# Row maxima in two bf16 parts, expert picks from the logits, mask sums on GpSimd, attention rounds written out

## The diff under test

The maxima are split into two bf16 parts; the second is the difference from the first, rounded to bf16, and the third part and its row of the contraction are gone. The router takes the eight largest logits in place of the eight largest probabilities, marks the picks on the logits, exponentiates the shifted logits and the shifted top eight in one instruction, and no longer divides by the sum of all 64; that sum only multiplies the 1e-9 of the denominator. The pieces of this chain are spread over steps (0,11) to (1,2). The sum of the masks of a batch moves from VectorE to three bf16 additions on GpSimd, behind the norm of batch `t+1`, and VectorE waits for it before it overwrites the mask. All ten rounds are written out on every engine. The diff, cut to its core:

```diff
-KM = KT + 3
-NR = 14
+KM = KT + 2
+NR = 11
+UNPICKED, TAKEN = -3.0e38, 3.0e38
...
         nm = sb("nm", [P, 2, UNITS])
-        mp = sb("mp", [UNITS, 3, P], BF16)
-        mrest = sb("mrest", [UNITS, P])
+        mp = sb("mp", [UNITS, 2, P], BF16)
...
-        logit = sb("logit", [P, QT, E])
-        lmax = sb("lmax", [P, QT])
+        logit = sb("logit", [P, QT, E + 2])
         lsum = sb("lsum", [P, QT])
-        lrec = sb("lrec", [P, QT])
-        prob = sb("prob", [P, QT, E + 2])
+        prob = sb("prob", [P, QT, E + 8])
         top = sb("top", [P, QT, 8])
         repl = sb("repl", [P, QT, E + 2])
         M = sb("M", [P, QT, E], BF16)
         Macc = sb("Macc", [P, E], BF16)
-        mnew = sb("mnew", [P, E])
+        mnew = sb("mnew", [P, 3, E], BF16)
         gsum = sb("gsum", [P, QT])
...
-            def seq(t, par):
+            for t in range(B + 2):
                 for g in range(GROUPS):
-                    step(t, g, par)
-            seq(0, 0)
-            seq(1, 1)
-            seq(2, 0)
-            with eng.Fori(1, 3) as i:
-                seq(i * 2 + 1, 1)
-                seq(i * 2 + 2, 0)
-            for t in range(7, B + 2):
-                seq(t, t % 2)
+                    step(t, g, t % 2)
...
                     if u == 8 and has(t, g, "Xprev"):
                         pe.wait_ge(o_copied, pn + 1)
                         if has(t, g, "Mprev"):
-                            pe.wait_ge(mp_chain, 3 * mn + 2)
+                            pe.wait_ge(rows_ready, mn + 1)
...
                             act.activation(Z2[:, b], z2c[:], ACT.Copy).then_inc(z2c_ready, 1)
                         if (g, u) == (0, 13):
                             act.wait_ge(shifted_ready, b + 1)
-                            act.activation(prob[:, :, 0:E], logit[:], ACT.Exp).then_inc(prob_exp, 1)
+                            act.activation(prob[:], prob[:], ACT.Exp).then_inc(prob_exp, 1)
...
+            def sum_masks(b):
+                if isinstance(b, int) and b == 0:
+                    pool.wait_ge(mask_cleared, 1).then_inc(pool_passed, 1)
+                else:
+                    pool.wait_ge(mask_ready, b).then_inc(pool_passed, 1)
+                    pool.wait_ge(rank_done, b).then_inc(pool_passed, 1)
+                pool.tensor_tensor(mnew[:, 0:2, :], M[:, 0:2, :], M[:, 2:4, :], ALU.add).then_inc(t_chain2, 1)
+                pool.wait_ge(t_chain2, 2 * b + 1).then_inc(pool_passed, 1)
+                pool.tensor_tensor(mnew[:, 2, :], mnew[:, 0, :], mnew[:, 1, :], ALU.add).then_inc(t_chain2, 1)
+                pool.wait_ge(t_chain2, 2 * b + 2).then_inc(pool_passed, 1)
+                pool.tensor_tensor(Macc[:], Macc[:], mnew[:, 2, :], ALU.add).then_inc(macc_ready, 1)
...
                 if g == 0:
                     if F:
                         norm(t + 1)
+                    if routed:
+                        sum_masks(t - 2)
                     if earlier and routed_to_slots(t - 3):
                         scatter(t - 3, 1 - par, 19, 24)
                 if g == 1:
...
                 dve.tensor_copy(mp[:, 0, :], src).then_inc(mp_chain, 1)
-                dve.wait_ge(mp_chain, 3 * n + 1)
-                dve.tensor_tensor(mrest[:], src, mp[:, 0, :], ALU.subtract).then_inc(mp_chain, 1)
-                dve.wait_ge(mp_chain, 3 * n + 2)
-                dve.tensor_copy(mp[:, 1, :], mrest[:]).then_inc(mp_chain, 1)
-                dve.wait_ge(mp_chain, 3 * n + 3)
-                dve.tensor_tensor(mp[:, 2, :], mrest[:], mp[:, 1, :], ALU.subtract).then_inc(rows_ready, 1)
+                dve.wait_ge(mp_chain, n + 1)
+                dve.tensor_tensor(mp[:, 1, :], src, mp[:, 0, :], ALU.subtract).then_inc(rows_ready, 1)
...
                     b = t - 2
                     if has(t, g, "R"):
-                        if (g, u) == (0, 2):
-
-                            dve.tensor_reduce(mnew[:], M[:].rearrange("p q e -> p e q"), AX.X, ALU.add
-                                              ).then_inc(t_chain2, 1)
-                            dve.wait_ge(t_chain2, b + 1)
-                            dve.tensor_tensor(Macc[:], Macc[:], mnew[:], ALU.add).then_inc(macc_ready, 1)
                         if (g, u) == (0, 11):
                             dve.wait_ge(logit_done, b + 1)
-                            dve.tensor_tensor(logit[:], psC[:, 0:QT * E].rearrange("p (q e) -> p q e", q=QT),
+                            dve.tensor_tensor(logit[:, :, 0:E], psC[:, 0:QT * E].rearrange("p (q e) -> p q e", q=QT),
                                               rbias[:].unsqueeze(1).to_broadcast([P, QT, E]), ALU.add
                                               ).then_inc(r_chain, 1)
-                            dve.wait_ge(r_chain, r_count(b, 1))
-                            dve.tensor_reduce(lmax[:], logit[:], AX.X, ALU.max).then_inc(r_chain, 1)
-                            dve.wait_ge(r_chain, r_count(b, 2))
-                            dve.tensor_tensor(logit[:], logit[:], lmax[:].unsqueeze(2).to_broadcast([P, QT, E]),
+                            dve.wait_ge(r_chain, r_count(b, 1)).then_inc(dve_passed, 1)
+                            for q in range(QT):
+                                last = dve.max(top[:, q, :], logit[:, q, 0:E])
+                            last.then_inc(r_chain, 1)
+                        if (g, u) == (0, 12):
+                            dve.wait_ge(r_chain, r_count(b, 2)).then_inc(dve_passed, 1)
+                            first = top[:, :, 0:1]
+                            dve.tensor_tensor(prob[:, :, E:E + 8], top[:], first.to_broadcast([P, QT, 8]), ALU.subtract)
+                            dve.tensor_tensor(prob[:, :, 0:E], logit[:, :, 0:E], first.to_broadcast([P, QT, E]),
                                               ALU.subtract).then_inc(shifted_ready, 1)
-                        if (g, u) == (0, 15):
+                            dve.wait_ge(shifted_ready, b + 1).then_inc(dve_passed, 1)
+                            dve.memset(top[:, :, TOPK:8], UNPICKED).then_inc(r_chain, 1)
+                        if (g, u) == (0, 13):
+                            dve.wait_ge(r_chain, r_count(b, 3)).then_inc(dve_passed, 1)
+                            for q in range(QT):
+                                last = dve.match_replace(repl[:, q, :], top[:, q, :], logit[:, q, :], TAKEN)
+                            last.then_inc(r_chain, 1)
+                        if (g, u) == (0, 14):
+                            dve.wait_ge(r_chain, r_count(b, 4))
+                            dve.wait_ge(macc_ready, b + 1)
+                            dve.tensor_tensor(M[:], repl[:, :, 0:E], logit[:, :, 0:E], ALU.not_equal
+                                              ).then_inc(mask_ready, 1)
+                        if (g, u) == (1, 0):
                             dve.wait_ge(prob_exp, b + 1)
-                            pr = prob[:, :, 0:E]
-                            dve.tensor_reduce(lsum[:], pr, AX.X, ALU.add).then_inc(r_chain, 1)
-                            dve.wait_ge(r_chain, r_count(b, 3))
-                            dve.reciprocal(lrec[:], lsum[:]).then_inc(r_chain, 1)
-                            dve.wait_ge(r_chain, r_count(b, 4))
-                            dve.tensor_tensor(pr, pr, lrec[:].unsqueeze(2).to_broadcast([P, QT, E]), ALU.mult
-                                              ).then_inc(r_chain, 1)
-                            dve.wait_ge(r_chain, r_count(b, 5)).then_inc(dve_passed, 1)
-                            for q in range(QT):
-                                last = dve.max(top[:, q, :], prob[:, q, 0:E])
-                            last.then_inc(r_chain, 1)
+                            dve.tensor_reduce(lsum[:], prob[:, :, 0:E], AX.X, ALU.add)
+                            dve.tensor_reduce(gsum[:], prob[:, :, E:E + TOPK], AX.X, ALU.add).then_inc(r_chain, 1)
+                        if (g, u) == (1, 1):
+                            dve.wait_ge(r_chain, r_count(b, 5))
+                            dve.scalar_tensor_tensor(out=gsum[:], in0=lsum[:], scalar=1e-9, in1=gsum[:],
+                                                     op0=ALU.mult, op1=ALU.add).then_inc(r_chain, 1)
                             dve.wait_ge(r_chain, r_count(b, 6))
-                            dve.tensor_reduce(gsum[:], top[:, :, 0:TOPK], AX.X, ALU.add)
-
-                            dve.memset(top[:, :, TOPK:8], -1.0).then_inc(r_chain, 1)
-                            dve.wait_ge(r_chain, r_count(b, 7)).then_inc(dve_passed, 1)
-                            for q in range(QT):
-                                last = dve.match_replace(repl[:, q, :], top[:, q, :], prob[:, q, :], -2.0)
-                            last.then_inc(r_chain, 1)
-                            dve.wait_ge(r_chain, r_count(b, 8))
-                            dve.tensor_tensor(M[:], repl[:, :, 0:E], pr, ALU.not_equal).then_inc(mask_ready, 1)
-                        if (g, u) == (1, 1):
```

(26 more changed lines are left out.)

## The program it belongs to

```python
def _L0_attn_ref(x, ...):
    ...
    a1 = jax.nn.softmax(jnp.einsum('bhqd,bhkd->bhqk', q1, k1) / scale, axis=-1)
    a2 = jax.nn.softmax(jnp.einsum('bhqd,bhkd->bhqk', q2, k2) / scale, axis=-1)
    ...
    attn = a1 - lam.reshape(1, H, 1, 1) * a2
    o = jnp.einsum('bhqk,bhkd->bhqd', attn, v)
    ...

def _L0_ffn_ref(x, ...):
    ...
    router_logits = jnp.einsum('bsd,ed->bse', x, router_w) + bias
    ...
    router_probs = jax.nn.softmax(router_logits, axis=-1)
    topk_p, topk_i = jax.lax.top_k(router_probs, K)
    topk_p = topk_p / (jnp.sum(topk_p, axis=-1, keepdims=True) + 1e-09)
    ...
    slot = pos - group_starts          # how many earlier tokens picked this expert
    valid = slot < C
```

## The kernel as it stood

| what | value |
|---|---|
| median of three | 1511.38 us |
| profiled execution, its own time | 1512.99 us |
| its span | 1511.2 us |
| busy: TensorE, VectorE, ScalarE, GpSimd | 1328.3, 1040.2, 696.0, 525.4 us |
| row maxima of a score tile (L1231) | 680 ns each, 512 of them |
| `lmax` (L1304), `lrec` (L1313), `Macc` (L1297) on VectorE | 420, 179, 272 ns each |
| longest idle time of VectorE while it waited for scores, 560 to 960 us | 7.2 us |

### One profiled run, no edit

The page is one execution under the profiler, slowest core; times in us unless marked ns, Lnnn a source line. Parts: engine busy times, 40 slices in busy tenths (PEclk is TensorE's granted clock), DMA queues, the critical chain, the costliest instruction groups (busy, mean ns, idle before and its releaser), DMA issues. The chain is left out here.

```text
span 1511.2 us, 27943 instructions
## 1 busy us (share of the span) xinstructions
PE 1328.3 (88%) x8640; PEld 820.0 (54%) x8640; DVE 1040.2 (69%) x2326; ACT 696.0 (46%) x1330; POOL 525.4 (35%) x583
## 2 busy tenths in 40 slices
PE   6999999999964889888897889787689999999990
PEld 5999999999951323333332333222456655544440
DVE  6566666666643778989886898695447775577773
ACT  3433343334422567767675767456234444322220
POOL 2221122111212222476755575434000000177775
PEclk9999999999985899999998999899799999999995
DMA  7950000000006436172634354300068888667897
GB/s 220 405 219 1 0 0 0 0 0 0 1 3 125 86 55 110 30 140 58 115 86 75 74 85 95 53 10 5 1 241 286 285 284 284 220 196 197 198 175 64
DMA packets 100606, 169.25 MB, mean 112 GB/s; under 512 B 20851, under 2 KB 62202, under 8 KB 97306
## 3 DMA queue, kind: packets, MB, share of 16 engines
q1 hardware_dynamic: 91290, 152.47, 36.3%
q0 software_dynamic: 9216, 15.58, 6.5%
HBM read 96.10 MB, written 75.10 MB: 113 GB/s over the span
## 5 line engine op out<-in xcount | busy, mean ns | idle before, releaser
L1231 DVE TENSOR_REDUCE nm<-ps_m 128x1 f32<-128x512 f32 x512 | 324.6, 680 | 72.7 <-PE ps_m L767 71.3
L976 ACT ACTIVATE ex<-ps_e 128x512 f32<-128x512 f32 x512 | 289.3, 597 | 145.8 <-PE ps_e L782 143.0
L767 PE MATMUL ps_m<-stack 96*128 96x512 bf16 x512 | 203.3, 403 | 64.7 <-DVE nm L1231 35.7
L1781 POOL DMA_INDIRECT got<-expert_out,idx x144 | 141.3, 981 | 277.1 <-DMA expert_out<-yt 233.6
L782 PE MATMUL ps_e<-stack 99*128 99x512 bf16 x512 | 198.2, 389 | 9.7 <-ACT ex L976 6.7
L209 PE MATMUL y<-conv_w,X 128*128 (+1 forms) x1536 | 183.3, 277 | 0.0
L209 PE MATMUL y<-conv_w,hidden 128*128 (+1 forms) x1536 | 182.0, 275 | 0.0
L209 PEld LDWEIGHTS y<-conv_w,X 128*128 128x128 f32 x1536 | 178.0, 194 | 0.0
L209 PEld LDWEIGHTS y<-conv_w,hidden 128*128 128x128 f32 x1536 | 176.6, 192 | 0.0
L767 PEld LDWEIGHTS ps_m<-stack 96*128 96x128 bf16 x512 | 52.1, 102 | 223.3 <-DVE nm L1231 164.6
L161 POOL TENSOR_TENSOR X<-X,gb 128x512 f32<-128x512 f32 x64 | 66.4, 1037 | 306.1 <-PE y L209 306.1
(11 more groups left out here) (208 smaller groups left out, 1985.4 us busy)
## 6 DMA issues: line engine op xcount, KB each, us to landing
dispatched<-zrow SPq DMA_DIRECT2D x48, 512.0 KB, 5.4
stack<-parts_scratch SPq DMA_DIRECT2D x192, 128.0 KB, 6.2
rows<-dispatched SPq DMA_DIRECT2D x32, 768.0 KB, 5.2
expert_out<-yt SPq DMA_DIRECT2D x32, 768.0 KB, 3.8
gates_spread<-dense_gates SPq DMA_DIRECT2D x128, 128.0 KB, 3.6
parts_scratch<-parts SPq DMA_DIRECT2D x32, 384.0 KB, 2.5
wgu<-in_experts_gu SPq DMA_DIRECT2D x64, 128.0 KB, 2.0
wdn<-in_experts_down SPq DMA_DIRECT2D x64, 64.0 KB, 1.9
```

The costliest lines, as they stand in the source:

```text
L767: pe.matmul(ps_m[M_BANK[u]][:], stack[par][2 * mp_][0:KT, h, q * P:(q + 1) * P], stack[par][2 * mp_ + 1][0:KT, h, :], start=True, stop=Tru ...
L976: act.activation(ex[:, 4 * (c % 2) + u % 4, :], ps_e[u % 2][:], ACT.Exp, scale=float(HD) ** -0.5).then_inc(exp_done, 1)
L1231: dve.tensor_reduce(nm[:, g % 2, u:u + 1], ps_m[M_BANK[u]][:], AX.X, ALU.max, negate=True).then_inc(max_ready, 1)
L1781: pool.indirect_dma_start(got[m % NG][:, k, :], None, dram["rows_y"], bass.IndirectOffsetOnAxis(ap=idx[:, m, k:k + 1], axis=0)).then_inc(g ...
```

## A guess before measuring

VectorE and TensorE were taken to share the lead in the attention stage, coupled by three score banks. 17 us (VectorE work) + 8 (turn) - 4 (new stall) + 3 (register work, slow matmuls) = 24 us, so 1487 us, range 1466 to 1509.

## Timing with the edit

Faster: a run takes 1.5% less time than it did.

The kernel takes 1490.16 us, the median of four executions (1486.97 to 1493.39), against 1512.45 us before (1508.64 to 1517.94, four executions). The ratio is 0.985, with a 95% interval of 0.9812 to 0.9888, so 22.3 us are gone. The profiled execution took 1489.85 us, with a span of 1488.0 us.

A forecast was written before the change was run, and what follows sets the result against it.

The forecast's parts named there:

- the loop: All engines, rounds 3 to 6 written out: 8 us for the turn, minus 4 for a stall, plus 3 back.
- the turn: Between rounds 4 and 5, TensorE stands 8.62 us with nothing to wait for; written out, this should vanish, 8 us.
- slow matmuls and register work: After the loop's turn: slow-clock matmuls and register work no longer needed when written out, 3 us given back.
- The charge for a new stall: Written-out code already has a 4.50 us TensorE stall; one more of these was charged, 4 us.
- VectorE's work: Attention stage: 31 us of VectorE work removed, a little over half counted as time, 17 us.
- Its rule that the work is worth little where TensorE leads: Where the next batch is projected, VectorE 8.59 against TensorE 9.49 of 10 us busy: VectorE work is worth little.
- Its rule that the work is worth its full length where routing runs: Where routing runs beside the maxima, VectorE 9.43 and TensorE 8.77 of 10 us busy: VectorE work counts fully.
- The 18 us counted: Split of the maxima loses a cast and a subtraction, 286 and 279 ns, in 32 groups: 18 us of VectorE.
- Counted as 13 us of VectorE work: Routing loses mask sum, division and smaller pieces, with about 0.2 us added: 1.7 us in each of eight batches.
- The way to the other side: Rounds 3 to 6: two 4.50 us stalls each, plus mask waits; 44 us against 28 gain, about 1527 us.

## Afterwards

### Why the prediction came out right, and which steps did not

The total was close, 1487 us forecast and 1490.16 measured, but two of its terms were wrong in opposite directions and their errors cancelled. That it came so close was luck.

- **The main cause of the outcome is the loop, and it was sized too small.** The prediction gave the loop 7 us in all: 8 us for the turn, 3 for slow matmuls and register work, minus 4 for a new stall. Putting the loop back into the changed kernel cost 13.3 us (1503.45 against 1490.16), and taking it out of the kernel before gained 13.8 us (1499.86 against 1513.67). That is over half of the 22.3 us. At the turn TensorE stands 8 us with nothing to wait for, and the last group of round 4 takes 24.0 us in place of 17.3. In the kernel before the next group also runs partly at half clock, 21.2 us against 19.5 written out. A stop of GpSimd late in round 6 lasts longer with the loop, and the first group of round 7 behind it takes 24.2 us against 21.7 in the changed kernel, 27.8 against 22.1 in the kernel before; the prediction didn't see it.
- **The charge for a new stall was a misreading.** The prediction took a 4.50 us pause in code that was already written out for the same thing as the turn's, and charged 4 us for one more. That pause ended with the last load of the second score map's operands (landed at 545.43 us, matmul at 545.52). Written-out code brought no such stall.
- **VectorE's work was counted well and priced too high.** The prediction counted 31 us off VectorE, and 29.7 us went. It took a little over half as time, 17 us. The kernel before with its rounds written out and nothing else took 1499.86 us and the whole change 1490.16, so all of the VectorE part is worth 9.7 us. Its rule that the work is worth little where TensorE leads held: groups 2 and 3 of rounds 2 to 6 kept 16.3 to 16.6 and 17.2 to 17.3 us, but for the one at the turn. Its rule that the work is worth its full length where routing runs held for about two thirds, as long as TensorE's clock stayed up: groups 0 and 1 of a round took 34.9 us with 33.1 us of VectorE's work in the kernel before written out, and 32.8 us with 30.1 us in the changed kernel, both at full clock. What the prediction left out are falls of the clock to half at the start of a round. One made these two groups 1 to 2 us longer, and where only the changed kernel had it, 34.9 us became 34.5. That these falls account for all that is missing of the 17 us isn't shown, as their number differs between executions and only one of each kernel was traced.
- **The maxima in two parts.** The 18 us counted were 17.5 (1028.0 us busy with three parts, 1010.5 with two). With three parts put back alone the kernel took 1496.15 us, so they gave 6.0 us beside the new routing, and 9.6 us beside the old one (1499.86 against 1490.29; intervals of these ratios overlap). Beside the new routing 3.6 us of it lay in rounds 0 and 1 of the two traces, where the maxima's trip through memory starts earlier and the loads queued behind it land earlier, a path that the prediction did not price. With the old routing and no fall of the clock, groups 0 and 1 took 33.6 us with two parts and 34.9 to 35.1 with three, for 1.1 us of work, so there the split paid in full.
- **Routing.** Counted as 13 us of VectorE work, it took 11.5 us off (1022.0 us busy with the old chain, 1010.5 with the new). With the old routing put back alone the kernel took 1490.29 us, so it gave 0.1 us once the maxima had two parts, and 3.7 us while they had three (1499.86 against 1496.15); both are near the spread of the executions. At full clock the two routing groups of a round took 32.8 us with the new chain and 33.7 with the old one, so 1.4 us of work in a batch (11.5 over eight) were worth 0.9. The changed kernel's trace had a fall of the clock in each of rounds 3 to 7, that of the kernel with the old routing in three of these, and over rounds 2 to 6 this makes up for the gain (171.1 us against 171.0 in groups 0 and 1). Whether the new routing is the reason is open.
- **The way to the other side** had two parts: two stalls in each written-out round, and VectorE waiting for the mask sum on GpSimd. Neither occurred: VectorE had no idle time before it wrote the mask (L1318, 0.0 us in five batches), and GpSimd's three additions took 1.3 us a batch.

Open: why the pause at the turn is 8 us (more instruction packets are fetched there, 8 against 2 in 12 us, but their load was not varied alone); why the stop before the 114th scatter is longer with the loop (10.5 us against 8.9 in the changed kernel, 10.7 against 7.4 in the kernel before); what makes the clock fall in some rounds and not in others; and which part of the routing change, the spread, the shorter chain or the mask sum, gives or takes its share.

### What to carry to other kernels

Look at the place where a hardware loop turns before counting instructions: here a loop that turned once cost 12 to 14 us, more than the 9.7 us that 30 us less work on VectorE brought. Here two engines coupled through three banks shared the lead step by step, and removed work paid where VectorE was last (2.1 us for 3.0 us of work in groups 0 and 1 at full clock) and not elsewhere (nothing in groups 2 and 3). Group lengths of two traces show at once which these are, if rounds with the same clock are compared. An idle time without a releaser isn't yet a stall of the sequencer: compare its end with the landing of the loads that this instruction is the first to need.

### What the runs showed of the hardware beyond that

- GpSimd stopped before its 114th indirect scatter in all eight traces, whatever code stood there: for 7.4 to 10.7 us in six, and for 3.0 and 3.8 us in the two where GpSimd reached that scatter 13 to 15 us later. The count decides the place. With one scatter in 24 left out the norm came ahead of the stop, and the changed kernel took 4.6 us less (1485.58 against 1490.16, measured beside other executions of the kernel before, 1515.66 against 1512.45). The first group of round 7 accounts for 4.1 us of it; what the missing scatters save by themselves wasn't separated.
- Falls of TensorE's clock to 0.50 came at the starts of five rounds (3 to 7) in the changed kernel, where the kernel before had none in rounds 2 to 4. They aren't bound to the removed work: the kernel before written out, with all of VectorE's work, had them at the starts of rounds 3, 4 and 6, and the changed kernel with one scatter in 24 left out had none at the starts of rounds 3 and 5.
